# Cross attention with spilled softmax tiles: whole units for each transposed tile's trip, one POOL subtraction later, and a finer start of the second stage

## The chip, the core and the metric

The kernel runs on one core of a Trainium2 chip. The metric is the device time of one execution in microseconds (us). One more execution was recorded by the hardware profiler, and all rows below come from it. PE is TensorE's matmuls, PEld its weight loads, DVE VectorE, ACT ScalarE, POOL GpSimd, SP SyncE, which here issues nearly all DMA transfers in program order.

## What is computed

Three layers on x (16 samples of 64 tokens, 512 wide). The first is cross attention of the tokens to a context of 1601 rows per sample, 257 of them image rows with weights of their own. It takes most of the time.

```python
def _L0_xattn_ref(x, context, ...):        # x is layernormed by the caller
    q = rms_norm(linear(x, q_w, q_b), norm_q_w).reshape(B, L, NH, HD)          # 16 heads of 32
    k = rms_norm(linear(ctx_txt, k_w, k_b), norm_k_w).reshape(B, -1, NH, HD)
    v = linear(ctx_txt, v_w, v_b).reshape(B, -1, NH, HD)
    k_img = rms_norm(linear(ctx_img, k_img_w, k_img_b), norm_k_img_w).reshape(B, -1, NH, HD)
    v_img = linear(ctx_img, v_img_w, v_img_b).reshape(B, -1, NH, HD)
    out = (attention(q, k, v) + attention(q, k_img, v_img)).reshape(B, L, DIM)
    return linear(out, o_w, o_b)
...
x = x + _L0_xattn_ref(_layernorm(x), ctx_2048, ...)
x = x + _L0_attn_ref(_layernorm(x), ...)   # self attention, ternary weights, 8 bit activations
x = x + _L0_ffn_ref(_layernorm(x), ...)    # Hadamard transforms around a gated feed forward
```

## The kernel before

`build_cross` is the first stage (to about 1667 us of the profile), then come `build_self`, a transform and the feed forward.

**Samples and units.** A loop over 16 samples b (written out) handles each context in five units u: three of 384 text rows, one of 192, one of 258 image columns. For each unit SP loads the context into the one buffer `raw` (`load(b, u)`, L269), ACT casts it to its high part (`high`, L526) and POOL subtracts to get the low part (`split`, L405), which frees `raw`. PE multiplies high and low parts by the split weights: four blocks of keys (L918 to L920) and two or three tiles of values (L937 to L939), 13 value tiles per sample. ACT evacuates each key block twice, to `kT` and squared to `sq` (L517). POOL sums the four squares (`ssum`, L448 and twice L456), PE reduces them over partitions (`norms`, L950), DVE scales (L743), POOL takes the reciprocal root (L461), PE spreads it by transposes in the middle of the unit's last values tile (`factors`, L958), and DVE copies it to `rb` (L750).

**Scores, one unit late.** The scores of unit u-1 are made in unit u, in two rounds of eight heads (`previous(..., 0)` and `previous(..., 1)`, L1046). DVE multiplies each bank by `rb` into the big buffer `S` and keeps maxima (L713). The first of these waits until the sample before has done with the part of `S` that it overwrites (`pv_mm`).

**Softmax and a trip through memory, one sample late.** After a sample's text scores ACT runs the exponentials over `S` (L551). In the next sample DVE transposes each of 13 tiles in 32x32 blocks (`turn`, L661), by the table `TURNS`: per unit three groups, one between the two rounds of scores, one behind the second, one behind the norms. SP stores a turned tile to `p_spill` (`put`, "w", L318) and, when the store has landed, reads it back with the blocks regrouped (`get`, "r", four DMAs, L330). PE multiplies the tile with V (`weigh`, L1070), by the table `WEIGHED`: per unit one group at its head, one behind the second round of scores.

**SP's order** is written by hand in `step`: stores, read-backs, context loads `load(b, u)` and side transfers stand in one queue, and each may wait (`get` for the landing of its store, `load` for `lo_done`, the split that frees `raw`).

**Odd and even samples.** Each pair of samples shares side work: a slice of the feed forward's down weight is mixed by POOL in even samples and transformed by PE (L995) in unit 0 of odd ones, and the query projection for the next pair is made in odd ones. So PE has more to do in unit 0 of an odd sample.

**The second stage** (`build_self`) starts behind a barrier. It loads the spilled attention output in two halves (`attnT`), the output weight `wo`, constants, the residual `x` and four weights, in that order on SP. DVE adds the value bias to `attnT` (L1395) and the output bias to all eight tiles of `x` (L1416). PE multiplies by `wo` tile by tile (L1514), and DVE adds each tile into `x` (L1420), takes statistics (L1424), and goes on to the layernorm.

## Time and profile before

| | before |
|---|---|
| median of 3 runs | 2155.99 us (2141.81 to 2159.99) |
| the profiled execution | 2156.13 us |
| its span, first to last instruction | 2154.1 us |
| PE busy | 2003.9 us, 93% |
| PEld / DVE / ACT / POOL busy | 1620.4 / 1021.5 / 879.0 / 785.7 us |
| DMA | 313.57 MB, mean 146 GB/s |
| mean granted TensorE clock | 0.965 of full speed |

Times in rows count from the span's start. A row of a timeline reads: start, length, engine, line, operation, out<-in, shape, count, and in brackets how long the engine stood idle before it and who released it. A busy PE is one with a matmul in flight; where its clock is at half, it is just as busy. The first stage is 16 samples of about 100 us. The engine that waits least, PE, sets the pace, so a wait of another engine counts only where PE then waits for that engine.

### The profile page before, as it was taken

The numbers are of one execution on the slowest core, as the hardware profiler recorded it, in microseconds if no ns is written. First come the engines' busy times: TensorE is split into PE (matmuls) and PEld (weight loads), VectorE is DVE, ScalarE is ACT, GpSimd is POOL, SyncE is SP. The second block draws the span as 40 slices with busy tenths as digits, with TensorE's granted clock in tenths as the row PEclk, the third lists the DMA queues.
The fourth block names the chain that finished last, engine by engine and source line by source line (L and its number), as shares of the span: only waits on it lengthen the run. The fifth ranks groups of instructions, "written<-read, shape, count | busy, mean of one in ns | idle before, by whom it ended". The sixth has DMA issues, their size and how long they took to land. (4 is left out here: it accounts for less than half of the span.)

```text
span 2154.1 us, 48308 instructions
## 1 busy us (share of the span) xinstructions
PE 2003.9 (93%) x19781; PEld 1620.4 (75%) x19784; DVE 1021.5 (47%) x2393; ACT 879.0 (41%) x1553; POOL 785.7 (36%) x595
## 2 busy tenths in 40 slices
PE   6999999999999999999999999999998567699999
PEld 6778787877878787878777878787786236488887
DVE  3353535444544544444446354544554485544443
ACT  4354453526252526252544435352625224333222
POOL 4443344344344433452443344334431004033231
PEclk9999999999999999999999999999999876799999
DMA  4074648474756565665657474737461400132211
GB/s 162 31 209 151 201 130 245 124 224 139 211 156 188 174 204 143 183 195 152 194 145 218 131 218 133 226 120 224 146 197 27 184 1 2 33 112 90 93 59 49
DMA packets 207188, 313.57 MB, mean 146 GB/s; under 512 B 62364, under 2 KB 160088, under 8 KB 204664
## 3 DMA queue, kind: packets, MB, share of 16 engines
q1 hardware_dynamic: 205720, 308.35, 47.0%
q8 instruction: 156, 2.56, 0.5%
q10 hardware_dynamic: 1248, 2.14, 0.3%
q14 instruction: 64, 0.52, 0.1%
HBM read 201.73 MB, written 108.69 MB: 144 GB/s over the span
## 5 line engine op out<-in xcount | busy, mean ns | idle before, releaser
L511 ACT ACTIVATE b_kT<-b_kv,b_kbw,b_wqk 128x384 f32<-128x384 f32 (+2 forms) x320 | 198.3, 620 | 889.8 <-PE b_kv L920 887.0
L918 PE MATMUL b_kv<-b_hi,w_hi 128*128 128x384 f32 (+2 forms) x1280 | 418.3, 327 | 15.6 <-DVE w_lo L762 15.6
L920 PE MATMUL b_kv<-b_hi,w_lo 128*128 128x384 f32 (+2 forms) x1280 | 401.8, 314 | 0.0
L919 PE MATMUL b_kv<-b_lo,w_hi 128*128 128x384 f32 (+2 forms) x1280 | 401.4, 314 | 0.0
L650 DVE COPY b_V<-b_kv 128x512 f32<-128x512 f32 (+1 forms) x208 | 143.8, 691 | 510.9 <-PE b_kv L939 510.9
L937 PE MATMUL b_kv<-w_hi,b_hi 128*128 128x512 f32 (+1 forms) x832 | 346.6, 417 | 0.0
L938 PE MATMUL b_kv<-w_lo,b_hi 128*128 128x512 f32 (+1 forms) x832 | 330.3, 397 | 0.0
L939 PE MATMUL b_kv<-w_hi,b_lo 128*128 128x512 f32 (+1 forms) x832 | 330.1, 397 | 0.0
L713 DVE CUSTOM_DVE_ANT_0 b_S<-b_s,b_rb 128x384 f32<-128x384 f32 (+1 forms) x600 | 259.8, 485 | 128.5 <-PE b_s L1046 123.1
L918 PEld LDWEIGHTS b_kv<-b_hi,w_hi 128*128 128x128 f32 x1280 | 243.2, 190 | 68.5 <-issue 60.3
L448 POOL TENSOR_TENSOR b_ssum<-b_sq 128x384 f32<-128x384 f32 (+2 forms) x80 | 70.4, 880 | 609.8 <-ACT b_sq L517 609.8
L551 ACT ACTIVATE b_S<-b_S,b_nm,b_rq 128x256 f32<-128x256 f32 (+2 forms) x256 | 266.3, 1045 | 1.0
L405 POOL TENSOR_TENSOR b_lo<-b_raw,b_hi 128x1536 fp32r<-128x1536 f32 (+2 forms) x80 | 236.7, 2959 | 35.0 <-ACT b_hi L526 35.0
L661 DVE STREAM_TRANSPOSE b_S<-b_S 128x1024 f32<-128x1024 f32 (+1 forms) x195 | 225.9, 1200 | 47.8 <-ACT b_S L551 47.8
L919 PEld LDWEIGHTS b_kv<-b_lo,w_hi 128*128 128x128 f32 x1280 | 243.8, 190 | 0.0
L920 PEld LDWEIGHTS b_kv<-b_hi,w_lo 128*128 128x128 f32 x1280 | 243.4, 190 | 0.0
L939 PEld LDWEIGHTS b_kv<-w_hi,b_lo 128*128 128x128 f32 (+1 forms) x832 | 154.8, 186 | 38.9
L937 PEld LDWEIGHTS b_kv<-w_hi,b_hi 128*128 128x128 f32 (+1 forms) x832 | 155.7, 187 | 32.5 <-issue 4.3
L938 PEld LDWEIGHTS b_kv<-w_lo,b_hi 128*128 128x128 f32 (+1 forms) x832 | 155.6, 187 | 30.8 <-issue 2.9
L517 ACT ACTIVATE b_sq<-b_kv,b_kb 128x384 f32<-128x384 f32 (+2 forms) x320 | 166.8, 521 | 0.0
L456 POOL TENSOR_TENSOR b_ssum<-b_ssum,b_sq 128x384 f32<-128x384 f32 (+2 forms) x160 | 140.3, 877 | 53.0 <-ACT b_sq L517 50.5
L1070 PEld LDWEIGHTS b_o<-b_S,b_V 128*32 128x32 f32 (+1 forms) x6240 | 93.6, 110 | 79.0 <-issue 47.2
(202 smaller groups left out, 2723.7 us busy)
## 6 DMA issues: line engine op xcount, KB each, us to landing
b_S<-p_spill SPq DMA_DIRECT2D x750, 128.0 KB, 3.2
p_spill<-b_S SPq DMA_DIRECT2D x180, 512.0 KB, 3.6
b_raw<-in_ctx_txt SPq DMA_DIRECT2D x48, 768.0 KB, 6.8
f_wraw<-in_w_up_gate SPq DMA_DIRECT2D x32, 512.0 KB, 3.6
b_raw<-in_ctx_img SPq DMA_DIRECT2D x16, 516.0 KB, 5.9
b_spare<-in_q_w SPq DMA_DIRECT2D x7, 1024.0 KB, 7.6
b_raw<-in_ctx_txt SPq DMA_DIRECT2D x16, 384.0 KB, 5.1
p_spill<-b_S SPq DMA_DIRECT2D x15, 384.0 KB, 3.2
```

The source lines that it names most:

```text
L405: pool.tensor_tensor(lo[slot][:, 0:n], raw[:, 0:n], hi[slot][:, 0:n].bitcast(F32), ALU.subtract).then_inc(lo_done, 1)
L511: nc.scalar.activation(kT[:, oc, 0:n], k_ps[:, 0:n], ACT.Identity, bias=kbw[:, v, oc:oc + 1], scale=wqk[:, v, oc:oc + 1]).then_inc(k_done, 1)
L517: nc.scalar.activation(sq[:, oc % 2, 0:n], k_ps[:, 0:n], ACT.Square, bias=bias).then_inc(sq_done, 1)
L551: nc.scalar.activation(keys, keys, ACT.Exp, bias=nm[:, v, p:p + 1], scale=rq[:, 0, b:b + 1], accum_out=sums[:, v, p:p + 1]).then_inc(eimg_ ...
L661: dve.transpose(tile, tile).then_inc(turn_done, 1)
L713: dve.tensor_tensor_reduce(out=S[:, k0:k0 + keys, p, :], in0=s_ps[p % 4][:, at:UNIT_REAL[u]].rearrange("p (k n) -> p k n", n=BK), in1=rb[: ...
L918: pe.matmul(out, w_hi[:, w, c, o], h[:, c, :], start=c == 0, stop=False)
L919: pe.matmul(out, w_hi[:, w, c, o], l[:, c, :], start=False, stop=False)
L920: last = pe.matmul(out, w_lo[:, w, c, o], h[:, c, :], start=False, stop=c == C - 1)
L937: pe.matmul(out, h[:, c, k], w_hi[:, w, c, :], start=c == 0, stop=False)
L938: pe.matmul(out, h[:, c, k], w_lo[:, w, c, :], start=False, stop=False)
L939: last = pe.matmul(out, l[:, c, k], w_hi[:, w, c, :], start=False, stop=c == C - 1)
```

## The change

Five edits are made together.

1. `TURNS` and `WEIGHED`: tiles 3, 4 and 5 are transposed in unit 1 and weighed at the head of unit 2, 6 (behind unit 1's norms), 7 and 8 a unit later, and so on. Nothing is weighed in the middle of units 1 to 3 any more. SP's hand written order follows.
2. In SP's order tile 2's read-backs stand ahead of `load(b, 2)`, and tile 12's ahead of `load(b + 1, 0)`.
3. PE makes the first round of a unit's scores ahead of the weightings at the unit's head, not behind them.
4. POOL's `split(b, 1)` in unit 0 stands behind the last sum of squares, not behind the first.
5. The second stage: `wo` is loaded at the end of the first stage into `spare`, which now lives on (the last copies of the first stage use `kT` in its place), attention output and residual come in parts of 1, 3 and 4 tiles, and DVE adds biases and residuals part by part.

```diff
-TURNS = (((0, 1), (2,), (3, 4)), ((5, 6, 7), (), ()), ((8, 9, 10), (), ()), ((11, 12), (), ()), ((), (), ()))
-WEIGHED = (((), ()), ((0, 1, 2), (3,)), ((4, 5), (6,)), ((7, 8), (9,)), ((10,), (11, 12)))
+TURNS = (((0, 1), (2,), ()), ((3, 4, 5), (), (6,)), ((7, 8, 9), (), (10,)), ((11, 12), (), ()), ((), (), ()))
+WEIGHED = (((), ()), ((0, 1, 2), ()), ((3, 4, 5), ()), ((6, 7, 8), ()), ((9, 10), (11, 12)))
...
-                    move(b - 1, (("w", 0), ("w", 1), ("r", 0), ("w", 2), ("r", 1)))
+                    move(b - 1, (("w", 0), ("w", 1), ("r", 0), ("w", 2), ("r", 1), ("r", 2)))
                     load(b, 2)
-                    move(b - 1, (("r", 2), ("w", 3), ("w", 4), ("r", 3), ("r", 4)))
                     if b % 2 == 0:
                         load_slice(b // 2)
-                    move(b - 1, (("w", 5), ("w", 6), ("r", 5), ("w", 7), ("r", 6)))
+                    move(b - 1, (("w", 3), ("w", 4), ("r", 3), ("w", 5), ("r", 4), ("r", 5)))
                     load(b, 3)
-                    move(b - 1, (("r", 7),))
                     if b % 2:
                         store_slice(b // 2)
-                    move(b - 1, (("w", 8), ("w", 9), ("r", 8), ("w", 10), ("r", 9)))
+                    move(b - 1, (("w", 6), ("r", 6), ("w", 7), ("w", 8), ("r", 7), ("w", 9), ("r", 8), ("r", 9)))
                     load(b, 4)
-                    move(b - 1, (("r", 10),))
                     if b % 2 and t < NT:
                         load_wq(t)
-                    move(b - 1, (("w", 11), ("w", 12), ("r", 11)))
+                    move(b - 1, (("w", 10), ("r", 10), ("w", 11), ("w", 12), ("r", 11), ("r", 12)))
                     if not last:
                         load(b + 1, 0)
-                    move(b - 1, (("r", 12),))
...
+                sp.wait_ge(wd_out, 16 * (B // 2))
+                sp.dma_start(keep["wo"], io["o_w"]).then_inc(keep["wo_in"], 16)
                 store(B - 1)
...
-                        if u + 1 < UNITS:
+                        if 0 < u < UNITS - 1:
                             split(b, u + 1, (UNITS * bb + u + 1) % 2)
-                        elif not last:
+                        elif u and not last:
                             split(b + 1, 0, (UNITS * bb + u + 1) % 2)
                         for oc in (2, 3):
...
+                        if u == 0:
+                            split(b, 1, (UNITS * bb + 1) % 2)
...
+                        previous(b, bb, u, 0)
                         if b:
                             for t in WEIGHED[u][0]:
                                 weigh(b - 1, t)
-                        previous(b, bb, u, 0)
...
+    FIRST_OF = (0, 1, 4, 8)
...
-                sp.dma_start(wo[:], io["o_w"]).then_inc(wo_in, 16)
-                for half in range(2):
...
+                for part in range(PARTS):
+                    tiles = slice(FIRST_OF[part], FIRST_OF[part + 1])
+                    cols = slice(P * FIRST_OF[part], P * FIRST_OF[part + 1])
+                    sp.dma_start(attnT[:, :, cols], keep["o_spill"][:, :, cols]).then_inc(attn_in[part], 16)
+                    sp.dma_start(x[:, tiles, :], io["x"][:, tiles, :]).then_inc(attn_in[part], 16)
+                    if part == 0:
+                        sp.dma_start(ob_row[:], io["o_b_row"]).then_inc(vb_in, 16)
...
+                for part in range(PARTS):
+                    dve.wait_ge(attn_in[part], 32)
+                    cols = slice(P * FIRST_OF[part], P * FIRST_OF[part + 1])
+                    for c in range(C):
+                        dve.tensor_scalar(attnT[:, c, cols], attnT[:, c, cols], vbs[:, c:c + 1], None,
+                                          ALU.add).then_inc(vb_done, 1)
+                    for t in range(FIRST_OF[part], FIRST_OF[part + 1]):
+                        dve.tensor_tensor(x[:, t, :], x[:, t, :], ob_row[:], ALU.add).then_inc(ob_done, 1)
+                        if part < 2:
+                            residual(t)
+
+                for t in range(FIRST_OF[2], NT):
+                    residual(t)
```

On SP, in an even sample, the queue from tile 0's store on stands so before. L318 is a store, L330 x4 the read-backs of one tile, L269 a context load, L296 and L297 the slice of the down weight.

```order
L318 DMA p_spill<-b_S 128x1024 x2
L330 DMA b_S<-p_spill 32x4x256 x4
L318 DMA p_spill<-b_S 128x1024
L330 DMA b_S<-p_spill 32x4x256 x4
L269 DMA b_raw<-in_ctx_txt 128x1536
L330 DMA b_S<-p_spill 32x4x256 x4
L318 DMA p_spill<-b_S 128x1024 x2
L330 DMA b_S<-p_spill 32x4x256 x8
L296 DMA b_spare<-in_w_down 128x16x64
```

And so behind the change:

```order
L318 DMA p_spill<-b_S 128x1024 x2
L330 DMA b_S<-p_spill 32x4x256 x4
L318 DMA p_spill<-b_S 128x1024
L330 DMA b_S<-p_spill 32x4x256 x8
L269 DMA b_raw<-in_ctx_txt 128x1536
L296 DMA b_spare<-in_w_down 128x16x64
L297 DMA b_wsd<-in_ws_dp_row 128x64
L318 DMA p_spill<-b_S 128x1024 x2
L330 DMA b_S<-p_spill 32x4x256 x4
```

Tile 2's four read-backs moved ahead of the context load (x4 became x8), and the slice's load moved ahead of the stores of tiles 3 and 4.

On PE, the turn from unit 0 to unit 1, before: the transposes of `factors`, the second half of the last values tile, then three tiles weighed, then the first round of scores.

```order
L958 MATMUL b_s<-b_ident,b_ms 128x128 x3
...
L939 MATMUL b_kv<-w_hi,b_lo 128x512
L1070 MATMUL b_o<-b_S,b_V 32x64 x48
L1046 MATMUL b_s<-b_kT,b_q 64x384 x8
L918 MATMUL b_kv<-b_hi,w_hi 128x384
```

Behind the change (its lines are two lower, L1068 are the weightings, L1044 the scores):

```order
L956 MATMUL b_s<-b_ident,b_ms 128x128 x3
...
L937 MATMUL b_kv<-w_hi,b_lo 128x512
L1044 MATMUL b_s<-b_kT,b_q 64x384 x8
L1068 MATMUL b_o<-b_S,b_V 32x64 x48
L916 MATMUL b_kv<-b_hi,w_hi 128x384
```

The two groups changed places; the counts are the same here.

On POOL, unit 0 of an odd sample, before and behind the change. `b_lo` is the split, `b_ms` the reciprocal root.

```order
L448 TENSOR_TENSOR b_ssum<-b_sq 128x384
L405 TENSOR_TENSOR b_lo<-b_raw,b_hi 128x1536
L456 TENSOR_TENSOR b_ssum<-b_ssum,b_sq 128x384 x2
L461 TENSOR_TENSOR b_ms<-b_ms,b_mhalf 128x3
L488 TENSOR_TENSOR b_S<-b_e_one,b_ratio 128x8
```

```order
L446 TENSOR_TENSOR b_ssum<-b_sq 128x384
L454 TENSOR_TENSOR b_ssum<-b_ssum,b_sq 128x384 x2
L403 TENSOR_TENSOR b_lo<-b_raw,b_hi 128x1536
L461 TENSOR_TENSOR b_ms<-b_ms,b_mhalf 128x3
L488 TENSOR_TENSOR b_S<-b_e_one,b_ratio 128x8
```

The split went behind the two later sums and now stands straight ahead of the root.

## Rows read from the trace of the kernel before

**Rows 1.** The page, busy time: us, share of the span, instructions.

```profile
PE 2003.9 (93%) x19781; PEld 1620.4 (75%) x19784; DVE 1021.5 (47%) x2393; ACT 879.0 (41%) x1553; POOL 785.7 (36%) x595
```

**Rows 2.** Waits of PE: us in total, times, longest us.

```profile
PE b_s L950 <- POOL b_ssum L456: 26.5, 32, 1.8
PE b_o L1070 <- DMA b_S<-p_spill: 22.4, 13, 3.3
```

**Rows 3.** Timeline of PE: sample 7 (735.79), then sample 8, unit 0 to 1.

```profile
735.79 0.83 PE L950 MATMUL b_s<-b_ones,b_ssum 128*128 128x1 f32 x6 [1.73 <-POOL b_ssum L456]
...
819.93 0.62 PE L950 MATMUL b_s<-b_ones,b_ssum 128*86 128x1 f32 x6 [0.32 <-POOL b_ssum L456]
...
840.94 0.83 PE L950 MATMUL b_s<-b_ones,b_ssum 128*128 128x1 f32 x6 [0.94 <-POOL b_ssum L456]
...
845.84 0.49 PE L958 MATMUL b_s<-b_ident,b_ms 128*128 128x128 f32 x3
...
847.65 1.10 PE L1070 MATMUL b_o<-b_S,b_V 128*32 128x64 f32 x64
851.79 0.65 PE L1070 MATMUL b_o<-b_S,b_V 128*32 128x64 f32 x32 [3.04 <-DMA b_S<-p_spill]
852.38 0.90 PE L1046 MATMUL b_s<-b_kT,b_q 32*64 32x384 f32 x16
```

**Rows 4.** Timeline of SP's queue, sample 8: start, length of issue.

```profile
838.65 0.43 SPq L318 DMA_DIRECT2D p_spill<-b_S  x1
...
841.57 0.38 SPq L269 DMA_DIRECT2D b_raw<-in_ctx_txt  x1
842.54 1.88 SPq L330 DMA_DIRECT2D b_S<-p_spill  x4
```

**Rows 5.** From issue to landing: L330 at 842.5, then L330 at 852.9.

```profile
DMA to landing us min/median/max: 6.1/6.7/7.8
...
DMA to landing us min/median/max: 2.5/2.8/3.0
```

**Rows 6.** Timelines of POOL and ACT, unit 0 of sample 8.

```profile
835.32 3.52 POOL L405 TENSOR_TENSOR b_lo<-b_raw,b_hi 128x1536 fp32r<-128x1536 f32 x1 [0.34 <-ACT b_hi L526]
838.79 2.10 POOL L456 TENSOR_TENSOR b_ssum<-b_ssum,b_sq 128x384 f32<-128x384 f32 x2
842.05 0.87 POOL L461 TENSOR_TENSOR b_ms<-b_ms,b_mhalf 128x3 f32<-128x3 f32 x1 [1.16 <-DVE b_ms L743]
...
837.85 0.57 ACT L517 ACTIVATE b_sq<-b_kv,b_kb 128x384 f32<-128x384 f32 x1
```

**Rows 7.** Timeline between the stages: SP, DVE, PE, and PE's tiles 4 and 5.

```profile
1670.83 1.27 SPq L1272 DMA_DIRECT2D c_attnT<-o_spill  x2
...
1678.46 1.68 DVE L1395 TENSOR_SCALAR c_attnT<-c_attnT,c_vbs 128x512 f32<-128x512 f32 x4 [6.77 <-DMA c_attnT<-o_spill]
...
1680.28 8.62 PE L1514 MATMUL c_o<-c_wo,c_attnT 128*128 128x512 f32 x16 [13.94 <-DVE c_attnT L1395]
...
1701.88 7.11 PE L1514 MATMUL c_o<-c_wo,c_attnT 128*128 128x512 f32 x16
```

**Rows 8.** The load for sample 9's unit 0: issue, landing, ACT's cast.

```profile
903.81 0.38 SPq L269 DMA_DIRECT2D b_raw<-in_ctx_txt  x1
...
DMA to landing us min/median/max: 7.8/7.8/7.8
...
914.21 1.47 ACT L526 CAST b_hi<-b_raw 128x1536 fp32r<-128x1536 f32 x1
```

**Rows 9.** Stretches: us; busy (x) of PE, PEld, DVE, ACT, POOL; PEclk; DMA share, GB/s.

```profile
20.00:1640.00 1620.00, 1569.21 (x16608) 1288.18 (x16606) 752.64 (x2037) 699.86 (x1290) 667.08 (x533) 0.99 0.57 169
444.30:447.70 3.40, 3.40 (x11) 3.40 (x12) 3.22 (x10) 0.00 (x0) 0.04 (x1) 0.50 0.57 158
823.20:826.60 3.40, 3.40 (x11) 2.70 (x10) 0.43 (x1) 3.40 (x7) 0.46 (x2) 0.50 0.00 0
1600.80:1604.20 3.40, 3.40 (x17) 2.81 (x16) 0.76 (x3) 0.00 (x0) 0.86 (x1) 1.00 0.66 171
```

More of the change, by code:

```diff
@@ L206, in build_cross @@
         last_pt = [buf[:, i * D:(i + 1) * D].rearrange("p (k n) -> p k n", k=4)
-                   for buf in (raw, spare[:].rearrange("p a n -> p (a n)")) for i in range(3)]
+                   for buf in (raw, kT[:].rearrange("p c n -> p (c n)")) for i in range(3)]
         ident = sb("b_ident", [P, P])
@@ L1255, in build_self @@
         bit_weights = ["w_q", "w_k", "w_v", "w_o"]
-        CONSTS = (("ident", ident), ("ones", ones), ("mask", mask), ("o_b_row", ob_row))
+        CONSTS = (("ident", ident), ("ones", ones), ("mask", mask))
         N_CONST = 16 * len(CONSTS)
@@ L1386, in quantise @@
                         dve.tensor_scalar(xq[:, t, :], xn[:, t, :], RND, RND, ALU.add, ALU.subtract).then_inc(xq_done, 1)
-                dve.wait_ge(vb_in, 16)
-                me.step(dve.tensor_tensor(vbs[:], vb[:, 0, :], vb[:, 1, :], ALU.add))
-                me.settle()
-                for half in range(2):
-                    dve.wait_ge(attn_in[half], 16)
-                    cols = slice(half * T // 2, (half + 1) * T // 2)
-                    for c in range(C):
-                        dve.tensor_scalar(attnT[:, c, cols], attnT[:, c, cols], vbs[:, c:c + 1], None,
-                                          ALU.add).then_inc(vb_done, 1)
                 def ternary(n):
@@ L1411, in means, with residual @@
                     dve.reciprocal(wscale[:, ws], wmean[:, ws]).then_inc(wscale_done, 1)
-                dve.wait_ge(const_in, N_CONST)
-                dve.wait_ge(x_in, 16)
-                for t in range(NT):
-                    me.step(dve.tensor_tensor(x[:, t, :], x[:, t, :], ob_row[:], ALU.add))
-                me.settle()
-                for t in range(NT):
+                def residual(t):
                     dve.wait_ge(x1_mm, t + 1)
+                    dve.wait_ge(ob_done, t + 1)
                     dve.tensor_tensor(x[:, t, :], m_ps[t % 2][:, :], x[:, t, :], ALU.add).then_inc(x1_done, 1)
@@ L1504, in _ @@
                         pe.wait_ge(const_in, N_CONST)
-                    pe.wait_ge(vb_done, C * (1 + t // (NT // 2)))
+                    pe.wait_ge(vb_done, C * sum(t >= n for n in FIRST_OF))
                     if t in MEANS:
                         half = MEANS.index(t)
-                        pe.wait_ge(abs_done, 2 * half + 2)
+                        pe.wait_ge(abs_done, 2 * half + 3)
                         pe.matmul(t_ps[half][:, 0:2], ones[:], asum[:, 2 * half:2 * half + 2], start=True,
@@ L1909, in build @@
             "o_spill": out if until == "cross" else dram("o_spill", [P, C, T])}
+    whole = ExitStack()
+    keep["spare"] = whole.enter_context(nc.sbuf_tensor("b_spare", [P, 2, NF * SLICE], F32))
+    keep["wo"] = keep["spare"][:].rearrange("p a n -> p (a n)").rearrange("p (c n) -> p c n", c=C)
+    keep["wo_in"] = whole.enter_context(nc.semaphore("wo_in"))
     with ExitStack() as ctx:
@@ L1914, in build @@
     if until == "cross":
+        whole.close()
         return
-    with ExitStack() as ctx:
+    with whole, ExitStack() as ctx:
         keep["x"] = ctx.enter_context(nc.sbuf_tensor("x", [P, NT, D], F32))
```

25 lines of the change are left out of this document (12 added, 13 removed).

## The prediction

> **What bounds the kernel now.** I read the page first. TensorE is busy for 2003.9 of 2154.1 us and the next engine for less than half [rows 1]: a change pays only where TensorE stands still or runs at half clock. The waits of PE come next [rows 2], then the timeline around each kind of wait [rows 3], then the engines and queues that release them [rows 4 to 6]. The reader is to see three kinds of stall that the change touches.
>
> (a) The norms of a unit (L950) wait for POOL's sum of squares: 26.5 us in 32 waits [rows 2], 16 in unit 0 and 16 in unit 4. In unit 4 one is 0.32 us; in unit 0 it is 0.94 in an even sample and 1.73 in an odd one [rows 3]. 16 of 0.32 are 5.1, the rest is 21.4; 8 of 0.94 and 8 of 1.73 are 21.4 too.
>
> (b) The weightings of the sample before (L1070) wait for a tile read back from memory: 22.4 us in 13 waits [rows 2]. The one shown is at tile 2, the last of the three that stand ahead of unit 1's block: tiles 0 and 1 run at 847.65, then 3.04 us of nothing [rows 3].
>
> (c) Between the two big stages PE waits 13.94 us for its first matmul of L1514, and its fifth tile starts only at 1701.88 [rows 7].
>
> **Term 1, POOL's order in unit 0.** Before, `split` (3.52 us) stands between the first sum and the last two [rows 6]. In the even sample shown the last square ends at 837.85 + 0.57 = 838.42, but the two sums run only from 838.79 to 840.89; PE stood idle from 840.94 - 0.94 = 840.0 [rows 3]. Behind the change the last sum follows its square: 838.5 + 1.05 (half of the 2.10 for two) = 839.5, before PE wants it. What is late next is `split(b,1)` itself and the reciprocal root queued behind it on POOL (L461, 0.87 us): 839.5 + 3.52 + 0.87 = 843.9. PE wants that root for the transposes (L958) that stood at 845.84 [rows 3], less the 0.94 saved, or 844.9. About 1 us of cover is left; the lower operand itself is wanted only by unit 1's keys. So unit 0 gives back nearly all of its 21.4 us. The first samples are shorter in their waits, so I take 20. Bounds: 14 if the root comes 0.5 us late in each of 16 samples and a little else remains, 21.4 if nothing does. Unit 4's 5.1 us stay, its order is untouched.
>
> **Term 2, the read-backs.** Before, SP issues tile 2's store at 838.65, the next context load at 841.57 and tile 2's four read-backs from 842.54 to 844.42 [rows 4]. Those four take 6.1 to 7.8 us to land; four of the same size with no load ahead of them take 2.5 to 3.0 [rows 5]. The last, issued at 843.99, lands at 851.8 and PE resumes at 851.79. Behind the change the read-backs stand ahead of the load. They still wait for the store (their issue does not move), but the last lands at about 844.0 + 3.0 = 847.0. PE came to tile 2 at 851.79 - 3.04 = 848.75; it now comes 0.94 sooner (term 1) and 0.90 later, since the first round of scores, 0.90 us [rows 3], stands ahead of the weightings: 848.7. That is 1.7 us of cover where 3.04 were missing. The waits at tile 3, in the middle of unit 1, go with the new table, which weighs 3, 4 and 5 at the head of unit 2 and turns them in unit 1, nearly a whole unit earlier. I take 21 of 22.4. Bounds: 22.4, and 12 if the read-backs still take 6.1 us (843.99 + 6.1 = 850.1, which leaves 1.4 of 3.04 us).
>
> A rule bears on this. The Trainium skill, "DMA: Bandwidth & Descriptors", section "Queues, rings and completion order", says that the increment that tells of a landing is written only after the earlier writes of the same DMA engine. By that rule a small read-back behind a large load pays for the load, as the 7.8 against 3.0 us show, and now the load pays for the read-backs. By the rule alone the context load would be the next thing to be late.
>
> DVE gains nothing by the moved scores: its first scores of a unit overwrite the tiles being weighed and wait for them (`pv_mm`), so they start after scores plus weightings as before. Two transposes leave unit 0 and one stands behind the norms of units 1 and 2, where DVE waits for PE anyway. These edits I cost at nothing.
>
> **Term 3, the loads that now wait.** The tightest context load is that of the next sample's unit 0: issued at 903.81, landed 7.8 us later at 911.6, and wanted by ACT's cast at 914.21 [rows 8]: 2.6 us of cover. It now stands behind tile 12's read-backs, 1.9 us later (one row of four takes 1.88 [rows 4]), with less beside it. Cover about 1. Unit 2's load is issued at about 844.5, behind the last read-back of [rows 4]; with 7.8 us to land like the one of [rows 8] it is there at 852.3. ACT casts it behind unit 1's second key block, and PE begins unit 1's keys at 852.38 + 0.90 - 3.9 (what it saves by then) = 849.4; two blocks of 12 matmuls, at 17 in 3.4 us [rows 9], end at 854.2. About 2 us of cover. I allow 1 us in all for these and for the root of term 1; the bounds are 0, and 1.9 (one row of four read-backs) in eight samples = 15.
>
> **Term 4, the clock.** Half-rate stretches follow the stalls: 444.3 to 447.7, behind a wait of kind (b), with 11 matmuls of PE in 3.4 us at 0.50 where a stretch of values work at 1.00 has 17 [rows 9]. One such stretch thus costs 3.4 x (1 - 11/17) = 1.2 us. The loop's mean clock, 0.99 rounded over 1620 us, leaves room for some ten or so such stretches. Laying the view of stretches over it, I count twelve, eight behind waits (a) in odd samples and (b), and four in unit 4, where the wait was only 0.32 us (823.2). Eight are worth 9.6 us. I take half, 5: the small matmuls around them stay and one stretch needs no long wait. The Trainium skill, "TensorE: Matmul & The Clock Gate", section "HAM oscillation — how this bites in real kernels", lays such drops to idle gaps of PE alone. By that all eight go and the term is 9.6; the stretch at 823.2 speaks against gaps as the only cause.
>
> **Term 5, the start of the second stage.** The output weight (1 MB) is loaded in the tail of the first stage into a buffer that lives on. The other loads are cut into 1, 3 and 4 tiles, residual input beside each. The first half of the attention data was issued at 1670.83 behind the weight, and DVE's first add on it starts at 1678.46 [rows 7]. Now three 256 KB loads are issued by about 1672 and land within about 2.5 us, as the small ones of [rows 5] do, by 1674.5. PE starts at about 1675 instead of 1680.3. It then pays twice for DVE standing between: tile 1 waits for DVE's residual, statistics and four adds, tile 4 likewise; six DVE instructions of half a us (four adds of 512 columns take 1.68 [rows 7]) make some 3 us each. A tile takes 3.5 us of PE (16 matmul rows, two tiles, 7.11 us [rows 7]), tile 0 1.2 more with a half-rate start: 1675 + 4.7 + 3 + 10.5 + 3 = 1696, against 1701.88. With a half-rate stretch behind each of the two waits it is 1699. I take 5. Bounds 1 and 8. Behind tile 4 the work is the same, so the shift stays.
>
> **The sum.** 20 + 21 + 5 + 5 - 1 = 50 us. The profiled execution took 2156.13 us (span 2154.1), the median of the runs shown is 2155.99, so either gives 2106.
>
> **Rivals.**
> *The read-back is late whatever stands behind it.* Its chain (last exponential, transpose, store, read) does not hang on PE, so what term 1 saves in an even sample would come back as a longer wait in (b). For it: the store's landing sets the read's issue. Against it: 6.1 to 7.8 us with the load ahead, 2.5 to 3.0 without. It leaves (a) in odd samples, 13.8, the 0.90 of moved scores in eight, 7, and terms 4 and 5 at about 4: 2156 - 25 = 2131. Chance 0.12.
>
> *The loop gains, the rest does not.* The two waits of term 5 eat the early start and the clock falls as often: 2156 - 41 + 1 = 2116. Chance 0.14.
>
> *The clock follows the waits wholly*, and the stage start gives 8: 20 + 22 + 10 + 8 - 1 = 59, 2097. Chance 0.10.
>
> *Slower: the context load is late.* SP issues in order, so a load behind read-backs that wait for stores lands late; ACT's cast stops its queue, then the exponentials, then the whole chain. Each us beyond the cover of 1 us costs 15. It cancels 50 when the load lands 1 + 50/15 = 4.3 us later than reckoned, and 5.9 us give 2156 + 24 = 2180. Since the load has only 512 KB more ahead of it, 0.03; a part of it, or this and the first rival, leave the time within 1%: 0.06.
>
> **How the numbers follow.** Forecast 0.55, the rivals 0.12, 0.14, 0.10, 0.09. A measurement of this kernel tells about 1% from no change, so faster begins at 2134. The forecast, the second and the third rival and nine in twelve of the first are faster: 0.55 + 0.14 + 0.10 + 0.09 = 0.88. Same is 0.03 + 0.06 = 0.09, slower 0.03. The range runs from the third rival less a little, 2094, to the first, 2130; it leaves out 0.12 to 0.15 at the top and a few hundredths at the bottom.
>
> **What would show it.** The waits of PE: its norms row should fall from 26.5 to 5 to 8 us, its weighting row from 22.4 to under 3. In SP's timeline four read-backs should stand before the load and land in about 3 us. POOL's split in unit 0 should end some 4 us later. PE's first L1514 should start 5 us behind the stage's first load issue instead of 10. Wrong would be: a new row of PE waiting for the root (L958), for the high part of the context, or ACT waiting for a context load.

## The result and the profile behind the change

The changed kernel takes 2099.6 us in the median of 4 runs (2098.55 to 2100.14), beside 2153.1 us for the kernel before in 4 runs (2141.81 to 2159.99). The ratio is 0.9756, with a 95% interval of 0.9712 to 0.98. The forecast was 2106, its range 2094 to 2130. The time was 6 us under the forecast and inside the range. What follows asks whether the reasons were right too.

The page of the changed kernel, busy time (answers to [rows 1]), and its waits of PE (us in total, times, longest; answers to [rows 2]; lines are two lower than before):

```profile
PE 1989.0 (95%) x19784; PEld 1614.7 (77%) x19784; DVE 1043.0 (50%) x2397; ACT 877.4 (42%) x1553; POOL 785.6 (37%) x595
```
```profile
PE c_o L1519 <- DVE c_attnT L1423: 13.6, 2, 10.8
PE b_s L948 <- POOL b_ssum L454: 10.6, 32, 1.1
...
PE c_t L1514 <- issue: 3.1, 1, 3.1
```

The norms' wait fell from 26.5 to 10.6 us. The weightings' wait for read-backs, 22.4 us before, has no row left at all. In the second stage there is a new wait of 3.1 us, and in the loop one of 1.2 us (`b_kv` L916, once), for which the profile names no cause.

The end of the first stage, the last `b_oT` of DVE, moved from 1667.24 us of the span to 1604.97: 62.3 us sooner. From there to the first transposes of the second stage it takes 64.1 us where it took 63.8, and from them to 2.5 us before the end of the span 425.8 where it took 420.6. 62.3 - 0.3 - 5.2 = 56.8 is the difference of the two spans (2154.1 and 2097.4). So the loop gave more than the whole, and the rest gave a little back. These are one profiled execution of each kernel; how far two of the same program differ is said below.

Three timelines of sample 8 show the turn from unit 0 to unit 1 now: PE with the norms and the head of unit 1, POOL, and SP's queue (start, length, and in brackets the idle time ahead). They answer to [rows 3], [rows 6] and [rows 4].

```profile
814.55 0.40 PE L937 MATMUL b_kv<-w_hi,b_lo 128*128 128x512 f32 x1
814.78 0.73 PE L948 MATMUL b_s<-b_ones,b_ssum 128*128 128x1 f32 x6
815.37 0.48 PE L935 MATMUL b_kv<-w_hi,b_hi 128*128 128x512 f32 x1
...
821.36 0.90 PE L1044 MATMUL b_s<-b_kT,b_q 32*64 32x384 f32 x16
822.19 1.55 PE L1068 MATMUL b_o<-b_S,b_V 128*32 128x64 f32 x96
823.66 0.44 PE L916 MATMUL b_kv<-b_hi,w_hi 128*128 128x384 f32 x1
```
```profile
813.50 1.02 POOL L454 TENSOR_TENSOR b_ssum<-b_ssum,b_sq 128x384 f32<-128x384 f32 x1 [1.06 <-ACT b_sq L517]
814.47 3.50 POOL L403 TENSOR_TENSOR b_lo<-b_raw,b_hi 128x1536 fp32r<-128x1536 f32 x1
818.14 0.87 POOL L461 TENSOR_TENSOR b_ms<-b_ms,b_mhalf 128x3 f32<-128x3 f32 x1 [0.17 <-DVE b_ms L741]
```
```profile
815.92 3.02 SPq L330 DMA_DIRECT2D b_S<-p_spill  x5
819.03 0.38 SPq L269 DMA_DIRECT2D b_raw<-in_ctx_txt  x1
```

POOL's last sum ends at 814.5, PE's norms begin at 814.78 with no idle time, and the 96 weightings of three tiles run without a hole. SP issues tile 2's read-backs (the last four of the x5) before the load. POOL's subtraction, which frees the load's buffer, has ended by then (814.47 + 3.50 = 817.97), so the load waits for nothing. Those four and that load, from issue to landing:

```profile
L330 SPq DMA_DIRECT2D b_S<-p_spill x4: 302/432/433, 817.2 to 818.5; - x4
...
DMA to landing us min/median/max: 3.2/3.5/3.9
```
```profile
L269 SPq DMA_DIRECT2D b_raw<-in_ctx_txt x1: 378/378/378, 819.0 to 819.0; - x1
...
DMA to landing us min/median/max: 7.1/7.1/7.1
```

The last read-back lands at 818.5 + 3.9 = 822.4. PE comes to tile 2, the last 32 of the 96 matmuls, at 823.1. The cover is 0.7 us here. It is not the same everywhere: in sample 12 it is nil, in sample 1 it is 2.4.

### The profile page after: what moved, and what is told of

The parts are those of the page before. It is cut to its first block and busy times, and to the rows that moved or that the text cites. A ratio compares the mean times of both kernels' runs of the same rounds, so it can differ in the third digit from the quotient of the medians.

```text
span 2097.4 us, 48323 instructions
## 1 busy us (share of the span) xinstructions
PE 1989.0 (95%) x19784; PEld 1614.7 (77%) x19784; DVE 1043.0 (50%) x2397; ACT 877.4 (42%) x1553; POOL 785.6 (37%) x595
## 5 line engine op out<-in xcount | busy, mean ns | idle before, releaser
L916 PE MATMUL b_kv<-b_hi,w_hi 128*128 128x384 f32 (+2 forms) x1280 | 417.1, 326 | 16.8 <-DVE w_lo L760 15.6
L935 PE MATMUL b_kv<-w_hi,b_hi 128*128 128x512 f32 (+1 forms) x832 | 342.0, 411 | 0.0
L937 PE MATMUL b_kv<-w_hi,b_lo 128*128 128x512 f32 (+1 forms) x832 | 328.0, 394 | 0.0
L916 PEld LDWEIGHTS b_kv<-b_hi,w_hi 128*128 128x128 f32 x1280 | 242.1, 189 | 66.6 <-issue 57.0
L937 PEld LDWEIGHTS b_kv<-w_hi,b_lo 128*128 128x128 f32 (+1 forms) x832 | 153.5, 185 | 37.9
L1789 POOL TENSOR_TENSOR f_wlo<-f_wraw,f_whi 128x1024 fp32r<-128x1024 f32 x32 | 76.7, 2398 | 199.7 <-ACT f_whi L1799 199.7
```

Of the source, the lines that this page charges most:

```text
L916: pe.matmul(out, w_hi[:, w, c, o], h[:, c, :], start=c == 0, stop=False)
L935: pe.matmul(out, h[:, c, k], w_hi[:, w, c, :], start=c == 0, stop=False)
L937: last = pe.matmul(out, l[:, c, k], w_hi[:, w, c, :], start=False, stop=c == C - 1)
```

## The experiments

Twelve kernels were measured, in three groups. Each is told by its ratio to the kernel before, whose median was 2153.8 to 2154.3 us in each group. On that scale the changed kernel is at 0.9756.

**First: are two lines the whole gain of the loop?** Edit 4 alone, edit 2 alone (the read-backs of tile 2 ahead of `load(b, 2)`, nothing else), and both.

`b_pool` is the kernel before with edit 4:

```diff
-                        if u + 1 < UNITS:
+                        if 0 < u < UNITS - 1:
                             split(b, u + 1, (UNITS * bb + u + 1) % 2)
...
+                        if u == 0:
+                            split(b, 1, (UNITS * bb + 1) % 2)
```

`b_sp` is the kernel before with this, and `b_pool_sp` has both:

```diff
-                    move(b - 1, (("w", 0), ("w", 1), ("r", 0), ("w", 2), ("r", 1)))
+                    move(b - 1, (("w", 0), ("w", 1), ("r", 0), ("w", 2), ("r", 1), ("r", 2)))
                     load(b, 2)
-                    move(b - 1, (("r", 2), ("w", 3), ("w", 4), ("r", 3), ("r", 4)))
+                    move(b - 1, (("w", 3), ("w", 4), ("r", 3), ("r", 4)))
```

> The kernel before with edit 4 alone: POOL's split(b, 1) stands behind the last sum of squares in unit 0. Theory A (the two stalls hang together): in odd samples the norms' wait goes and PE keeps it, 8 x 2.1 us from start to start, and the half-rate stretches behind it go too, together 20 to 25 us; in even samples PE only comes sooner to tile 2's read-back, whose landing does not hang on PE, so the wait for the read-back grows from 22 to over 30 us. Time 2128 to 2134. Theory B (they are independent, as the forecast added them): the wait for the read-back stays at 22 us, time 2115 to 2123.

> The kernel before with one part of edit 2 alone: tile 2's read-backs stand ahead of load(b, 2) on SP. Theory A: those read-backs land in 3 us and not 7, the wait for the read-back (22.4 us) falls under 5, the norms' wait stays at 26 us; time 2125 to 2132. Rival: the read-back is late whatever stands behind it (its store lands late), the wait stays over 15 us, time above 2142.

> The kernel before with both: the split behind the last sum in unit 0, and tile 2's read-backs ahead of load(b, 2); tables, scores and second stage as before. Theory A: these two lines of the change are the whole gain of the loop, 55 to 62 us, time 2092 to 2100. Rival: without the scores ahead of the weightings and without the new table PE, which now comes sooner, waits for tiles 2 and 3 again, over 8 us in all, time 2105 to 2115.

Measured: edit 4 alone 2168.2 us, ratio 1.0057 (1.0035 to 1.0079); edit 2 alone 2150.1, 0.9979 (0.9953 to 1.0004); both 2160.4, 1.0033 (1.0014 to 1.0053). Edit 4 alone is a loss of 12 us, where term 1 had put a gain of 20 on it. Edit 2 alone gives 4 us or nothing, where its theory A had 22 to 29. In the waits of PE of the first and of the third, the norms' wait is as short as hoped, and the weightings' wait has more than doubled:

```profile
PE b_o L1072 <- DMA b_S<-p_spill: 46.5, 16, 4.5
...
PE b_s L952 <- POOL b_ssum L456: 6.5, 17, 1.1
```
```profile
PE b_o L1072 <- DMA b_S<-p_spill: 48.7, 22, 5.2
...
PE b_s L952 <- POOL b_ssum L456: 6.5, 17, 1.1
```

The timelines say why. `load(b, 2)` waits until `split(b, 1)` has freed `raw`. With edit 4 alone, POOL and SP of sample 8 read so:

```profile
844.43 3.50 POOL L405 TENSOR_TENSOR b_lo<-b_raw,b_hi 128x1536 fp32r<-128x1536 f32 x1
```
```profile
844.06 2.29 SPq L330 DMA_DIRECT2D b_S<-p_spill  x4
848.00 0.36 SPq L269 DMA_DIRECT2D b_raw<-in_ctx_txt  x1
848.45 1.80 SPq L330 DMA_DIRECT2D b_S<-p_spill  x4
```

The subtraction ends at 847.93, the load goes out at 848.00, and tile 2's read-backs stand behind it in the queue. From the end of tile 1's read-backs (846.35) SP has nothing to do but wait for POOL, and before the change there was no such gap (839.18 + 2.30 = 841.48, load at 841.57, [rows 4]). The line of the kernel before for tile 1's read-backs is

```profile
839.18 2.30 SPq L330 DMA_DIRECT2D b_S<-p_spill  x4
```

So the later subtraction does not only finish later: it holds up the whole queue. In 15 of the 16 samples of that trace the load goes out 0.07 us behind the subtraction's end (0.88 in the other).

With both edits the read-backs of tile 2 are out of the way, but the stores of tiles 3 and 4 are not. The load goes out at 845.75, then the stores, and the read-backs of tile 3 only 8.7 us later; the line in the second fence is what the two stores took to land:

```profile
846.18 1.28 SPq L318 DMA_DIRECT2D p_spill<-b_S  x2
854.84 3.84 SPq L330 DMA_DIRECT2D b_S<-p_spill  x8
```
```profile
DMA to landing us min/median/max: 8.6/8.8/8.9
```

In all 15 samples that weigh there, PE now waits in the middle of unit 1, where the old table has tile 3 (43.4 of the 48.7 us).

The same explains why edit 2 alone gave so little. Tile 2's wait did go as theory A had it, from 20.4 us to 2.0, but 14.9 us came at tile 3, where the kernel before had 1.5. In sample 6, behind a load that goes out at 637.42:

```profile
637.85 0.90 SPq L318 DMA_DIRECT2D p_spill<-b_S  x2
645.95 4.69 SPq L330 DMA_DIRECT2D b_S<-p_spill  x8
```

The trip of tile 3 was as late before (stores at 844.47, read-backs at 852.96 in sample 8); the wait at tile 2 had covered it. So the rival of `b_sp` had the number right and the reason wrong.

The Trainium skill ("DMA: Bandwidth & Descriptors", section "Queues, rings and completion order") has the completion word of a DMA engine written behind its earlier writes; a store of 512 KB behind a load of 768 KB that lands 8.6 us after its issue agrees, where two with no load ahead took 3.7 to 4.0 (below, `b_order`).

**Can SP's order alone mend it?** Both edits, and the stores of tiles 3 and 4 ahead of the load too.

In `b_order` SP's moves around the load are:

```diff
+                    move(b - 1, (("w", 0), ("w", 1), ("r", 0), ("w", 2), ("r", 1), ("r", 2), ("w", 3), ("w", 4)))
                     load(b, 2)
+                    move(b - 1, (("r", 3), ("r", 4)))
```

> The kernel before with edit 4, with tile 2's read-backs ahead of the load for unit 2, and with the stores of tiles 3 and 4 ahead of that load too; tables as before. With the first two alone PE waited 48.7 us in 22 waits, mostly for tile 3 in the middle of unit 1, where the read-back was issued 7 to 8 us behind its store, a store that stood behind the load. Theory one: the store behind the load is the late one; ahead of it, it lands in 2 to 3 us and the read-back starts 5 us sooner, though it then stands behind the load itself: the waits fall to 10 to 25 us and the time from 2160 to about 2130 to 2145. Theory two: the time between the transpose and the weighing is too short for two trips however they are ordered, and only the table helps: waits of 40 us or more, 2155 to 2165.

Measured: 2146.7 us, ratio 0.9936 (0.9902 to 0.9971), waits for read-backs 31.8 us in 16. From issue to landing, the stores of tiles 3 and 4, then tile 3's read-backs with the first of tile 4:

```profile
DMA to landing us min/median/max: 3.7/3.8/4.0
...
DMA to landing us min/median/max: 4.9/5.3/6.7
```

The stores landed in 4 us, where theory one had 2 to 3. Tile 3's read-backs went out at 843.04, 9.4 us behind POOL's last sum (833.62), where they had been 14.6 us behind it (854.84 and 840.27): 5.2 us sooner, the 5 of theory one. But they now stand behind the load, and take 4.9 to 6.7 us where the late ones took some 2.5. A third of the wait went; the 31.8 us left are more than the 25 that theory one allowed, and the time is just above its 2145. The order of the queue moves the long landing from the store to the read, and does not remove it.

**The table alone, and each loop edit taken out of the whole.**

`b_table` is the kernel before with edit 1: `TURNS`, `WEIGHED` and SP's moves as in the change, but with tile 2's read-backs behind the load, as below, and tile 12's behind `load(b + 1, 0)` likewise. `a_reads_old` is the changed kernel with the same lines (edit 2 undone):

```diff
-                    move(b - 1, (("w", 0), ("w", 1), ("r", 0), ("w", 2), ("r", 1), ("r", 2)))
+                    move(b - 1, (("w", 0), ("w", 1), ("r", 0), ("w", 2), ("r", 1)))
                     load(b, 2)
+                    move(b - 1, (("r", 2),))
```

`a_pool_old` is the changed kernel without edit 4, the reverse of the first diff, and `a_weigh_first` the one without edit 3:

```diff
-                        previous(b, bb, u, 0)
                         if b:
                             for t in WEIGHED[u][0]:
                                 weigh(b - 1, t)
+                        previous(b, bb, u, 0)
```

> The kernel before with edit 1 alone (tables and SP's order that follows, but the read-backs of tiles 2 and 12 behind the loads, POOL's order and PE's order at a unit's head as before). Theory one: the table removes only waits that edits 2 and 4 make, at tile 3 in the middle of unit 1. Alone it takes away some 2 us of waits for tile 3 and adds the norms wait of unit 1, so the time is within 5 us of the kernel before, 2150 to 2158, with tile 2's waits of some 17 us still there and those of the norms at about 30. Theory two: the table itself is the gain (fewer, larger groups of weightings, no interruption of the keys), and alone it gives 15 us or more, 2125 to 2138.

> The changed kernel with edit 2 undone: tile 2's read-backs stand behind the load for unit 2 again, tile 12's behind that for the next sample. POOL's late subtraction frees the context's buffer later, and the load waits for that; so the load and all that stands behind it in SP's queue move later. By this theory the read-backs of tile 2 are issued only when POOL's subtraction of unit 0 ends, and PE waits for them in every sample, as in the kernel that had edit 4 alone (46.5 us in 16 waits, up to 4.5), less the 0.90 us of scores that now stand ahead: about 46.5 - 14 = 32 us, and the time is 2130 to 2145. Against it: with the new table and the scores ahead there is cover enough, 2100 to 2108.

> The changed kernel with edit 4 undone: POOL's subtraction for unit 1 stands behind the first sum of squares again. By term 1 of the forecast the norms of unit 0 wait again: the row of norms goes from 10.6 to about 31 us (21.4 of unit 0, 5 of unit 4, 4 of unit 1) and the time rises by 20 us, to 2120. If a wait of PE costs more than the idle time that the row shows (1.31 and 2.10 us from start to start in unit 0 of even and odd samples, against 0.94 and 1.73 idle), the rise is 8 x 1.31 + 8 x 2.10 = 27 us, to 2127. If the clock falls with each such wait too, a few us more, to 2132. Against it: if most of the gain is the table's and the subtraction's place is worth little beside it, 2100 to 2110.

> The changed kernel with edit 3 undone: the weightings stand ahead of the first round of scores again. Theory A: tile 2's read-back landed with more than the 0.9 us to spare that the scores give, so no wait comes back and the time is that of the changed kernel within 3 us (2097 to 2103). Rival: the cover is used up in even samples, PE waits about 1 us in each of 8 samples, 2106 to 2112.

| kernel | median us | ratio (95%) | norms' wait of PE | read-backs' wait of PE |
|---|---|---|---|---|
| before | 2153.8 | 1 | 26.5, 32 | 22.4, 13 |
| edit 4 alone | 2168.2 | 1.0057 (1.0035, 1.0079) | 6.5, 17 | 46.5, 16 |
| edit 2 (tile 2) alone | 2150.1 | 0.9979 (0.9953, 1.0004) | 26.4, 32 | 17.1, 13 |
| edits 2 and 4 | 2160.4 | 1.0033 (1.0014, 1.0053) | 6.5, 17 | 48.7, 22 |
| edit 1 alone | 2163.6 | 1.0035 (1.0010, 1.0060) | 30.5, 47 | 28.5, 11 |
| all but edit 2 | 2140.7 | 0.9942 (0.9919, 0.9965) | 10.6, 32 | 34.5, 16 |
| all but edit 4 | 2126.9 | 0.9869 (0.9825, 0.9913) | 30.5, 47 | none |
| all but edit 3 | 2107.7 | 0.9782 (0.9749, 0.9815) | 10.6, 32 | 4.0, 7 |
| all | 2099.6 | 0.9756 (0.9712, 0.98) | 10.6, 32 | none |

Three of these rows, from the waits of PE of the kernels without edit 2, with edit 1 alone, and without edit 3:

```profile
PE b_o L1070 <- DMA b_S<-p_spill: 34.5, 16, 3.5
```
```profile
PE b_s L948 <- POOL b_ssum L454: 30.5, 47, 1.7
PE b_o L1068 <- DMA b_S<-p_spill: 28.5, 11, 4.2
```
```profile
PE b_o L1068 <- DMA b_S<-p_spill: 4.0, 7, 1.0
```

Taken out of the whole, edit 2 is worth 0.0186 of 2153.8, or 40 us, and edit 4 0.0113, or 24. The trace without edit 4 has the norms' wait that was expected (30.5, so the edit takes 19.9 us out of that row), and its median, 2126.9, is the 2127 that was worked out with 1.31 and 2.10 us for a wait. Edit 3 shows 0.0026, or 6 us (8 between the medians, as its rival had it); the intervals overlap, but seven waits of up to 1.0 us are back in its trace, all at the head of unit 1, where the cover is. Edit 1 lies between the kernel with edits 2 and 4 and the one with all but edit 3, 1.0033 and 0.9782: 54 us, edit 5 and tile 12's part of edit 2 among it. Yet of edits 1, 2 and 4 none, put in alone, gives more than 4 us, and two cost 8 and 12 (edit 2 alone was tried with tile 2 only, and its interval does not part it from nothing). So theory one of `b_table` was right that the table removes waits that the other edits make; alone it was 5 us slower than the range that I gave it. Its waits at tile 2 grew (28.3 of the 28.5 against 20.4 of the 22.4 before). In its trace of sample 8 the read-backs again stand behind the load and then have the 512 KB of the slice right behind them, where the kernel before had two stores. Whether that is the cause was not tried.

**The second stage, and what is left at the norms.**

`a_old_stage` is the changed kernel with edit 5 undone: the second stage is that of the kernel before, and the weight is loaded in it. `a_split1` has POOL's subtraction last in unit 1 too:

```diff
-                        if 0 < u < UNITS - 1:
+                        if 1 < u < UNITS - 1:
...
-                        if u == 0:
-                            split(b, 1, (UNITS * bb + 1) % 2)
+                        if u < 2:
+                            split(b, u + 1, (UNITS * bb + u + 1) % 2)
```

`a_stage2` has DVE's work at the start of the second stage in this order, `biases` being the adds to `attnT` of a part and `out_biases` those to `x`; `a_best` is both:

```diff
+                biases(0)
+                out_biases(0)
+                biases(1)
+                residual(0)
+                out_biases(1)
+                biases(2)
+                residual(1)
+                out_biases(2)
+                for t in range(2, NT):
+                    residual(t)
```

> The changed kernel with edit 5 undone: the second stage is that of the kernel before. The forecast's term 5 said that the edit is worth 5 us, so this would take 2105. What the two traces suggest: in the changed kernel PE starts the stage 9.9 us behind the last work of the first instead of 13.05, but tiles 1 and 4 wait for DVE, and tile 4 starts 34.98 us behind that point against 34.65 before, so the edit is worth nothing there: 2099 to 2101. From the fifth tile on the changed kernel took 5.2 us longer than the one before; if that comes from the new order of the stage and not from chance, this kernel is faster, about 2094 to 2096, and PE's time from its first transpose of the stage to the end is 423 us as before, not 428.

> The changed kernel with POOL's subtraction behind the last sum of squares in unit 1 too. In its trace the norms of unit 1 wait 0.27 us in 15 samples, which cost 0.57 us from start to start, since the weighing that covered POOL's subtraction in the middle of that unit went away with the table. Theory one (that wait is the same as unit 0's was): the row of norms waits falls from 32 waits and 10.6 us to some 17 and 6, and the time by 15 x 0.57 = 9 us, to 2091. Theory two (the subtraction has no spare time behind the last sum, unit 2's keys want it): the norms waits fall, but PE waits for the low part of the context or for the reciprocal root instead, 2099 to 2105.

> The changed kernel with DVE's adds of the second stage in another order: the value bias of the next part goes ahead of the residual of the part before, so that PE's tiles 1 and 4 do not wait for residual and statistics. In the changed kernel these two waits are 10.8 and 2.8 us, the first of them the start of the stage (10.8), and there is one of 3.1 us ahead of tile 4. Theory one (DVE standing between ate the early start): tile 4 starts 6 us sooner and the time falls by 6, to 2093 or 2094. Theory two (DVE is then the late one behind it, since it still has eight residuals and the layernorm to do): the waits of PE go and the first transposes come no sooner, 2099.

> The two edits of the two kernels before it in this batch together, on the changed kernel. If both theories one hold, the gains add up: 2099.6 - 9 - 6 = 2084 or 2085. If the clock is at half speed more often elsewhere when PE waits less, it gives a part back: 2088 to 2093.

Measured: `a_old_stage` 2102.5 us, 0.976 (0.9726 to 0.9794), so edit 5 is worth nothing that shows. `a_split1` 2094.4, 0.973 (0.9693 to 0.9766), with the norms' wait down to 6.1 us in 16: 5 us of the 9 that theory one gave, and the interval does not part it from none. No wait for the root or for the low part came in its place, but its trace has two waits at `b_kv` of 2.5 and 1.8 us without a named cause, where the changed kernel's has the one of 1.2. `a_stage2` 2093.3, 0.9709 (0.9675 to 0.9744). `a_best` 2085.0, 0.9683 (0.9649 to 0.9716), where 2084 or 2085 was expected. It is 15 us faster than the changed kernel (all four runs, up to 2087.9, lie below all of that one's, 2098.6 and more) and 69 faster than the one before.

The second stage's start, PE of the changed kernel (answers to [rows 7]), then DVE between its first two tiles and ahead of its fifth, then PE of `a_best`:

```profile
1614.84 6.71 PE L1519 MATMUL c_o<-b_spare,c_attnT 128*128 128x512 f32 x8 [10.76 <-DVE c_attnT L1423]
1624.36 12.25 PE L1519 MATMUL c_o<-b_spare,c_attnT 128*128 128x512 f32 x24 [2.82 <-DVE c_attnT L1423]
1639.74 0.35 PE L1514 MATMUL c_t<-c_asum,c_ones 128*128 128x2 f32 x2 [3.13 <-issue]
1639.95 7.11 PE L1519 MATMUL c_o<-b_spare,c_attnT 128*128 128x512 f32 x16
...
1669.10 1.06 PE L1528 MATMUL c_t<-c_identb,c_xq 128*128 128x128 bf16 x8 [14.94 <-DVE c_xq L1388]
```
```profile
1621.58 0.69 DVE L1408 TENSOR_TENSOR x<-c_o,x 128x512 f32<-128x512 f32 x1 [6.29 <-PE c_o L1519]
1622.31 0.69 DVE L1412 BATCH_NORM_STATS2 c_stats<-x 128x6 f32<-128x512 f32 x1
1622.92 1.39 DVE L1423 TENSOR_SCALAR c_attnT<-c_attnT,c_vbs 128x384 f32<-128x384 f32 x4
...
1637.98 1.66 DVE L1423 TENSOR_SCALAR c_attnT<-c_attnT,c_vbs 128x512 f32<-128x512 f32 x4
```
```profile
1609.64 17.01 PE L1527 MATMUL c_o<-b_spare,c_attnT 128*128 128x512 f32 x32 [10.95 <-DVE c_attnT L1423]
1626.48 0.28 PE L1522 MATMUL c_t<-c_asum,c_ones 128*128 128x2 f32 x2
1626.62 7.11 PE L1527 MATMUL c_o<-b_spare,c_attnT 128*128 128x512 f32 x16
...
1655.76 1.06 PE L1536 MATMUL c_t<-c_identb,c_xq 128*128 128x128 bf16 x8 [14.94 <-DVE c_xq L1388]
```

In the changed kernel DVE could add tile 1's bias long before, but it stands behind tile 0's residual, which waits 6.29 us for PE: PE waits for DVE, which waits for PE. Before tile 4 it is the same: the adds end at 1639.64 and PE goes on at 1639.74, though its row says "issue". With the biases ahead PE runs four tiles in one piece, and from the last `b_oT` (1599.59) to the first transposes it takes 56.2 us where the changed kernel takes 64.1. That is 7.9 us, a little over the 6 expected; `a_stage2` takes 56.6.

## Why the prediction was right

**Term 1, POOL's order in unit 0: 20 us.** Right in what happens in unit 0: no idle time is left there, unit 4's 16 waits stay, the root has its cover (it ends at 819.01, PE's transposes follow at 819.5). The size was right too: the waits of unit 0 were 20.0 us, and edit 4 alone takes 26.5 to 6.5. (They were 15 and not 16, since sample 0 has none there.) But the row fell only by 26.5 - 10.6 = 15.9, since the step overlooked that the new table takes the weighing out of unit 1's middle, which had covered POOL there: each sample now waits 0.28 us in unit 1, where before only sample 0 did, which has nothing to weigh. `a_split1` takes these waits away (10.6 to 6.1). Out of the whole the edit is worth 24 us, since each wait costs more than its idle time (below). What the step missed is `load(b, 2)`, which waits for the moved subtraction and holds the queue behind it. By itself the edit made the kernel 12 us slower.

**Term 2, the read-backs: 21 us.** The row of 22.4 us went entirely. The landing was put at 3.0 us and was 3.9, the cover at 1.7 and was 0.7. It was just enough, with nothing left in sample 12, and that was luck: `a_stage2` has the same program up to the end of the first stage, and in its trace two of these waits are back, 1.25 us in sample 6 and 1.07 in sample 12. Without edit 3 it is not enough. The step also gave the table only the waits at tile 3 that stand in the trace before, 1.5 us. By `b_sp` the read-backs' new place alone moves 14.9 us of waiting there, and only the table removes that. The step treated this term as an addition to term 1. It is its condition: taken out of the whole it is worth 40 us.

**The first rival** (what term 1 saves comes back as a longer wait for the read-back) had a chance of 0.12 and gave 2131. In the changed kernel it did not happen. But it is what happens in each kernel that has edit 4 and lacks the table or edit 2, and worse than I gave it, in odd samples too. The prediction named exponential, transpose, store and read as the chain of a read-back. The load at the head of the queue, by which the chain hangs on POOL too, was not among them, though [rows 4] and [rows 6] had both ends of it.

**Term 3, the loads: -1 us.** None was late. The one for unit 2 was issued at 819.03, landed 7.1 us later at 826.16, and ACT cast it at 829.17:

```profile
829.17 1.47 ACT L526 CAST b_hi<-b_raw 128x1536 fp32r<-128x1536 f32 x1
```

That is 3.0 us of cover where I had 2. In samples 6 to 11 the smallest cover of any load is 2.3 us, so the slower rival did not come near there; in the early sample 3, though, the load of unit 0 lands only 0.02 us ahead of its cast (0.41 in the same place before). The step's other idea, that the load now pays for the read-backs ahead of it, did not come true: the loads for unit 2 of samples 5 to 11 landed in 7.1 to 8.4 us before and land in 4.5 to 7.1 now. Why was not tried.

**Term 4, the clock: 5 us.** Mis-sized. In the loop the record of the granted clock has 44.4 us at half before and 10.2 us now. (Before, that is 13 stretches of 3.4 us, where the step counted twelve; three are left.) By the step's own price, 1.2 us for 3.4 us of it, the 34.2 us less are 12. The third rival was nearer (10). The Trainium skill ("TensorE: Matmul & The Clock Gate", section "HAM oscillation — how this bites in real kernels") lays such drops to gaps of PE, and the runs mostly agree: 75.1 us at half with edit 4 alone and its 46.5 us of waits. But long waits are not all of it: two of the three stretches that are left, at 405.8 and 798.3, begin 3.4 us behind waits for the norms of 0.32 us, and the 12 other waits of that length have no stretch behind them. The amount also differs between executions of one program. `a_stage2`, the same up to the end of the first stage, ended it 8.2 us later: its trace has 20.5 us at half there, worth 3.6 by the same price, and 3.9 us more idle time of PE, 2.3 of it the two read-backs above.

**Term 5, the second stage's start: 5 us.** The step that failed. Tile 4 starts 34.98 us behind the last `b_oT`, where it was 34.65 and where the step had 29. The two waits for DVE, 3 us each in the step, were right (2.82 and 3.13). Wrong were the start (9.9 us behind `b_oT` where it had 7.8; it was 13.05 before), tile 0, wholly at half clock (6.71 us where it had 4.7), and tiles 1 to 3, which it had at full clock (12.25 where it had 10.5). Nor did it set against the new waits the one that the kernel before had at its third tile and that went:

```profile
1693.11 8.80 PE L1514 MATMUL c_o<-c_wo,c_attnT 128*128 128x512 f32 x16 [4.20 <-DVE x L1420]
```

The idle time up to tile 4 fell only from 13.94 + 4.20 = 18.1 us to 10.76 + 2.82 + 3.13 = 16.7, and the matmuls of the four tiles rose from 8.62 + 8.80 = 17.4 to 6.71 + 12.25 = 19.0. How much of this start runs at half clock differs between traces: the same new stage took 61.9 and 61.2 us up to the transposes in the kernels without edit 2 and without edit 4, with 21 us at half clock, where the changed kernel has 64.1 and 27.7.

**Where the loop's other gain came from.** The terms gave the loop 20 + 21 + 5 - 1 = 45, and it gained 62.3. Idle time explains 15.9 + 22.4 = 38.3 and the clock some 12. Some 12 us are left, an estimate from one trace of each kernel. A part is that a wait breaks the overlap of matmuls. From the start of the last L939 ahead of the norms to the start of the next L937 the kernel before took 841.63 - 839.61 = 2.02 us; the changed kernel takes 815.37 - 814.55 = 0.82. The difference is 1.20 for an idle time of 0.94, so 0.26 beyond it. 28 waits went (15 in unit 0, 13 for read-backs) and 15 small ones came, which is 3.4 us. The other 8 or 9 I lay to the weighings in five groups a sample instead of eight. The traces bear it out: all times from the start of one matmul to the start of the next that begin or end at a weighting or a score, idle time left out, add up to 269.5 us before and 259.8 now. All kernels with the new table have 259.0 to 264.0 by this count, those without it 267.0 or more. No run changes the groups and leaves the waits as they are.

The last two starts are of the kernel before, in its timeline of PE:

```profile
839.61 0.39 PE L939 MATMUL b_kv<-w_hi,b_lo 128*128 128x512 f32 x1
...
841.63 0.47 PE L937 MATMUL b_kv<-w_hi,b_hi 128*128 128x512 f32 x1
```

**So why was the number right?** The sum was 50 and the spans differ by 56.7. The waits that the loop was to lose are those that it lost, but the loop gave 17 us more than the sum, from the clock and from the cheaper turns between groups; the stage start gave 0 instead of 5, and the rest took 5.2 us longer, for a reason that does not lie in the change (next section but one). That the errors nearly cancelled is luck, and so is that terms 1 and 2 could be added up: the prediction took them as independent, and they give their sum only with the table, to which it gave no more than the waits at tile 3.

## What to carry to other kernels

Before moving an instruction, ask what it frees, and who stands behind the one that waits for that: here a later subtraction freed a buffer later, a load waited for it at the head of an in-order queue, and small read-backs behind it made the kernel slower. Edits to such a chain are not added up one by one: three edits that alone made the kernel 4 us faster, 8 slower and 12 slower made it 47 us faster together (with edit 5, which by itself shows nothing), so test them by taking each out of the whole, not only by putting each in. And where an engine both feeds another and takes its results, issue all that feeds ahead of the first that takes; that was worth 8 us in a stage where finer loads alone gave nothing that showed.

## What the runs showed of the hardware

The part behind the first transposes of the second stage is the same code in all these kernels, and its time went with the granted clock that an execution happened to get. Stretches from there to the end, of the kernel before, the changed kernel and `a_best` (us; busy of PE, PEld, DVE, ACT, POOL; PEclk; DMA share, GB/s):

```profile
1731.03:2151.61 420.58, 375.33 (x2541) 294.73 (x2544) 213.53 (x237) 137.57 (x202) 108.82 (x50) 0.91 0.16 55
```
```profile
1669.10:2094.91 425.81, 383.14 (x2544) 300.67 (x2544) 213.59 (x237) 137.11 (x202) 108.89 (x50) 0.88 0.16 54
```
```profile
1655.80:2083.30 427.50, 385.43 (x2544) 303.09 (x2544) 213.34 (x237) 136.98 (x202) 108.87 (x50) 0.88 0.16 54
```

With 78.6, 98.6 and 106.8 us at half clock in them by the record of the granted clock, the time is 420.6, 425.8 and 427.5: 28 us more at half cost 7. It isn't the old stage against the new: the kernel without edit 2, with the new stage, had 420.5 us at a mean clock of 0.91, and two with the old stage, the changed kernel without edit 5 and the kernel before with edit 4 alone, had 427.5 each. A difference of 5 us between two profiled executions of this kernel is thus no evidence by itself; before these runs I had held it possible that edit 5 was behind it.
